# Cross-attention block, two layers and MLP: a transpose of maxima six products later, one tile's rows turned before its low probabilities, one look moved from the stage of values to the fold of keys

### What is the reference?

```python
# x is (4, 512, 512), xf_1 = xf_2 = ctx_2048 is (4, 64, 512)
# D, H, K, F = 512, 16, 128, 2048
def _cross_attention(q_in, kv_in, wq, bq, wk, bk, wv, bv, wo, bo, bias_k, bias_v):
    qh = (q_in @ wq + bq).reshape(b, q_len, H, K)
    kh = (kv_in @ wk + bk).reshape(b, t, H, K)
    vh = (kv_in @ wv + bv).reshape(b, t, H, K)
    kh = jnp.concatenate([kh, bias_k], axis=1)      # one more key and value per head
    vh = jnp.concatenate([vh, bias_v], axis=1)
    logits = jnp.einsum('bqhk,bthk->bhqt', qh, kh) / scale
    weights = jax.nn.softmax(logits, axis=-1)
    ctx = jnp.einsum('bhqt,bthk->bqhk', weights, vh).reshape(b, q_len, H * K)
    return ctx @ wo + bo

def _forward(x, xf_1, xf_2, ...):
    x = x + _cross_attention(_layer_norm(x, ln1_scale, ln1_offset), xf_1, ...)
    x = x + _cross_attention(_layer_norm(x, ln2_scale, ln2_offset), xf_2, ...)
    h = _layer_norm(x, ln_mlp_scale, ln_mlp_offset)
    return x + jax.nn.gelu(h @ w_fc1 + b_fc1, approximate=False) @ w_fc2 + b_fc2
```

### Which lines change?

`max_turn` of the third set of maxima goes from before the second group's first six products of the first tile to behind them; `max_spread` goes behind the other six. The transposing DMA of the fourth tile's rows is issued before that of the first tile's low probabilities instead of behind it. Six looks instead of five are taken in the fold of keys: one is taken after head 7, and the stage of values starts with look 6 in place of look 5.

```diff
-M_LOOKS = 5
+M_LOOKS = 6
...
                 for i in range(1, T):
                     turn_hi(base + i - 1)
+                    if i == 1:
+                        turn_rows(base + 3)
                     turn_lo(base + i - 1)
...
-                    if i + 2 < T:
+                    if 1 < i < T - 2:
                         turn_rows(base + i + 2)
...
                     if h == 3:
                         look_mag(l, 0)
-                    if h % 2 and h > GH:
-                        look_mag(l, (h - GH) // 2 + 1)
+                    if h % 2 and h >= GH - 1:
+                        look_mag(l, (h - GH + 1) // 2 + 1)
...
                 logits_of(base, 0)
+                logits_of(base, 1, range(C // 2))
                 pe.wait_ge(s_qkb, H * (l + 1))
                 max_turn(4 + 3 * l, gm_layer(l) + 4, 3, vw_max_bank)
-                logits_of(base, 1, range(C // 2))
+                logits_of(base, 1, range(C // 2, C))
                 max_spread(4 + 3 * l, 3, vw_max_bank)
-                logits_of(base, 1, range(C // 2, C))
                 vw(l, 0, 8)
```

### Where does the old version spend its time?

One profiled execution on the slowest core, in us unless ns is written; L12 is line 12 of the kernel. 1 busy time (PEld: TensorE's weight loads), 2 busy tenths in 40 slices (PEclk: granted clock), 3 DMA queues, 4 the chain that ended last, 5 costly groups with the idle time before them and its releaser, 6 DMA issues.

```text
span 924.6 us, 12112 instructions
## 1 busy us (share of the span) xinstructions
PE 910.0 (98%) x4185; PEld 478.1 (52%) x4185; DVE 602.8 (65%) x1001; ACT 384.4 (42%) x1012; POOL 378.6 (41%) x394
## 2 busy tenths in 40 slices
PE   8999999999999999999999999999999999999998
PEld 6888434444445788833444444444444444444443
DVE  5988888887766898878888886666543243232112
ACT  2483375565553166257565555544212111111111
POOL 0491115455441690110746774266635335341111
PEclk9999999999999999999999999999999999999999
DMA  9936424355877614501345486710011111001001
GB/s 325 349 103 190 109 57 101 71 92 118 194 178 185 214 57 142 160 19 35 69 79 103 84 191 169 230 21 15 11 57 13 23 46 23 12 11 46 1 1 46
DMA packets 147522, 91.35 MB, mean 99 GB/s; under 512 B 120450, under 2 KB 121090, under 8 KB 146436
## 3 DMA queue, kind: packets, MB, share of 16 engines
q1 hardware_dynamic: 146884, 89.94, 37.2%
q10 hardware_dynamic: 576, 0.62, 0.2%
HBM read 56.99 MB, written 4.19 MB: 66 GB/s over the span
## 4 chain that ended last, share of the span: by engine, by line
PE 74%; DVE 8%; issue 7%; DMA 5%; POOL 4%; ACT 2%; SPq 0%; DVEq 0%; POOLq 0%
PE kvp L1241 17%; PE pair L1256 17%; PE acc L1226 15%; PE pair L1204 14%; PE pair L1160 5%; PE kvp L1138 3%; DMA ls<-w_dram 3%; DVE mx L722 3%; POOL x L468 2%; PE acc L1150 1%; ACT ls L623 1%; DMA vreg<-weights_dram 1%; DVE mw L820 1%; DVE qk_bias L737 1%; PE kvp L1181 1%
## 5 line engine op out<-in xcount | busy, mean ns | idle before, releaser
L1071 DVE SCALAR_TENSOR_TENSOR qk_bias<-qk_bias,up 128x512 f16<-128x512 f32 x64 | 72.9, 1139 | 191.9 <-POOL qk_bias L544 191.9
L1256 PE MATMUL pair<-mreg,qk_bias 128*128 128x512 f16 x768 | 176.1, 379 | 0.2 <-DVE qk_bias L1071 0.2
L1204 PE MATMUL pair<-mreg,hT 128*128 128x512 f16 x768 | 172.1, 379 | 2.5 <-DMA hT<-xs 2.5
L688 ACT ACTIVATE qk_bias<-kvp,vec,dn_f 128x512 f32<-128x512 f32 x64 | 49.7, 777 | 209.2 <-PE kvp L1241 208.8
L1241 PE MATMUL kvp<-mreg,vreg 128*128 128x512 f16 x576 | 132.2, 379 | 0.0
L623 ACT ACTIVATE ls<-ls,ntop 128x64 f32<-128x64 f32 x512 | 125.2, 333 | 0.0
L1204 PEld LDWEIGHTS pair<-mreg,hT 128*128 128x128 f16 x768 | 74.3, 98 | 96.0 <-issue 4.4
L1256 PEld LDWEIGHTS pair<-mreg,qk_bias 128*128 128x128 f16 x768 | 74.9, 98 | 91.3 <-DVE qk_bias L1071 1.4
L1226 PE MATMUL acc<-vreg,pt_hi 128*128 128x512 f16 x512 | 115.7, 379 | 0.5 <-DMA pt_hi<-ph 0.5
L544 POOL TENSOR_SCALAR qk_bias<-qk_bias,up 128x512 f16<-128x512 f32 x64 | 45.6, 712 | 165.0 <-ACT qk_bias L688 164.6
L478 POOL TENSOR_TENSOR ls<-ls,tot 128x1024 f32<-128x1024 f32 x32 | 61.2, 1912 | 74.6 <-DVE tot L894 74.6
(11 more groups left out here) (130 smaller groups left out, 1212.9 us busy)
## 6 DMA issues: line engine op xcount, KB each, us to landing
vreg<-weights_dram SPq DMA_DIRECT2D x48, 512.0 KB, 5.8
ls<-w_dram SPq DMA_DIRECT2D x32, 256.0 KB, 3.0
mreg<-weights_dram SPq DMA_DIRECT2D x15, 512.0 KB, 5.4
x<-x_dram SPq DMA_DIRECT2D x4, 1024.0 KB, 5.8
vreg<-w_dram SPq DMA_DIRECT2D x4, 1024.0 KB, 5.5
mreg<-w_dram SPq DMA_DIRECT2D x4, 1024.0 KB, 7.1
y_dram<-x SPq DMA_DIRECT2D x16, 256.0 KB, 2.1
qk_bias<-rows_dram SPq DMA_DIRECT2D x2, 256.0 KB, 6.2
```

The costliest lines, as they stand in the source:

```text
L1071: v.scalar_tensor_tensor(gh[:, slot, 1], g32[:, slot], up[:, UP_G:UP_G + 1], gh[:, slot, 0], ALU.mult, ALU.subtract).then_inc(s_g, 1)
L1204: last = t_.matmul(pairs[slot][:, grp * BLK:(grp + 1) * BLK], hT[:, slot, half * C + c, :], m16[:, grp * GH:(grp + 1) * GH, b, c, mhalf, : ...
L1256: last = t_.matmul(pairs[q // 2][:, (q % 2) * BLK:(q % 2 + 1) * BLK], gh[:, f % 2, half, q * P:(q + 1) * P], w[:, whalf], start=(f == 0 an ...
```

### How long did it take before?

| | |
|---|---|
| time, median of 3 runs | 928.31 us (928.2 to 928.93) |
| profiled execution: its own time, its span | 926.36 us, 924.6 us |
| TensorE products, busy | 910.0 us (98%), 4185 instructions |
| VectorE, busy | 602.8 us (65%) |
| ScalarE, busy | 384.4 us (42%) |
| GpSimd, busy | 378.6 us (41%) |
| granted TensorE clock | 1.0 (mean over the span) |

### Did it help?

Run time stayed within half a per cent, down by 0.43%.

The changed kernel took 924.77 us (median of 17 runs, 923.40 to 927.99) beside 928.48 us for the kernel before: ratio 0.9957, 95% interval 0.9946 to 0.9967, so about 4.0 us faster (3.1 to 5.0). The two medians differ by 3.7 us.

The account below looks back on a forecast made before the run. The prediction took TensorE to bound the kernel, busy 910.0 of 924.6 us. Removing the transpose's wait in both layers, 2 x 1.4 = 2.8 us, was to bring 928.3 to 925.5 us, range 924.3 to 927.3.

Parts of the forecast that it names:

- TensorE's waits alone decide the end: Whole kernel: TensorE is busy 910.0 of 924.6 us, so only a wait that falls or appears can move the end.
- The look takes 0.68 us out ahead of the maximum, so the wait goes entirely: Stage of values: the moved look takes a 0.68 us reduction out ahead of VectorE's last maximum, so the transpose's wait vanishes.
- The sum, 2 x 1.4 = 2.8 us: Both layers: 1.4 us of transpose wait saved in each, 2.8 us off, 928.3 to 925.5 us.
- The evictions follow TensorE, and the banks come free in time: Products with output weights start about 1.35 us earlier per layer; evictions that waited for TensorE follow, banks free in time.
- the way to no gain that the prediction named: Scale chain only some 0.1 us earlier, evictions lag, TensorE stalls for banks, 1.3 us per layer given back: 928.6 us.
- The look added after the eighth head costs nothing: Fold of keys: VectorE idles 0.40 us before the next head's chunks and again before the one after, and catches up.
- Turning the fourth tile's rows earlier buys nothing, and the wait for the fifth tile's rows neither grows nor shrinks: Tile logits: no gain by itself; the following wait, 2.5 us for both layers, moves with TensorE at unchanged size.
- the chain runs through GpSimd's additions: Fifth tile's rows hang on GpSimd's five additions of 7.38 us, behind a chain starting at the third tile's logits' end.

### Why was the prediction right in direction and short in size?

**The main cause.** The change is faster because TensorE, which bounds the kernel, no longer stands still at a transpose that needs VectorE's last maximum. Before, it waited there 1.41 us in the first layer and 1.45 us in the second; after, not at all, since six products that need nothing late run in that time. The stage from the values to the first product with the output weights falls from 34.99 and 35.03 us to 33.32 us in both layers: 3.38 us in the traces, of 3.6 to 4.0 us measured in two series of runs (intervals 2.5 to 5.0). The rest lies within the intervals, and no run isolates it.

**TensorE's waits alone decide the end.** This held in kind, though a wait cost more than it showed, as the sum below tells. With the transpose alone moved the kernel took 0.9968 of the time before, with the look alone moved 0.9978, with the whole change 0.9957 and 0.9961. In the traces the two waits of 2.86 us fell to 0.29, to 1.38 and to nothing, and the two stages got shorter by 2.90, 1.48 and 3.38 us.

**The look takes 0.68 us out ahead of the maximum, so the wait goes entirely.** This held, and the look was needed for it: with the transpose moved but the look left, 0.29 us of wait stayed in the second layer of the one execution that was traced, none in the first; with both moved, none stayed. Measured from the start of the values, the last maximum comes 0.74 and 0.69 us earlier after the change than before.

**The sum, 2 x 1.4 = 2.8 us, was too small.** This is the step that missed: it took the idle time shown for what the wait costs, and the stages gave 3.38 us. Three terms lie in the stage. The idle time itself is 2.86 us. Next, twelve products that follow each other at 0.216 us (24 in 5.18 us) and start at 98.83 us would hand over at 101.42 us, yet the transpose started at 102.99 us: 1.57 us lost where the profile counts 1.41 us as idle, because the last product ahead of a wait is shown for its full 0.379 us, of which 0.163 us are otherwise covered by the next one. The profile models the ends of products, so the loss is read from the starts. In the second layer it is 1.62 us for 1.45 us. The Trainium skill says the same in "TensorE: Matmul & The Clock Gate", "Step-by-step: what each phase is for": the drain of one matmul overlaps the fill of the next, and an isolated one can't hide it; the trace agrees, with 0.16 and 0.17 us at the two breaks. Last, before, six products stood between the spread and the products with the output weights and took 1.40 us instead of 6 x 0.216 = 1.30 us; now the f32 products follow the spread at once, which saves another 0.10 us per layer. What costs the 0.10 us isn't shown; it is not the change from f16 to f32 as such, as the f32 transpose behind the eighteen f16 products starts without it (103.62 - 99.73 = 3.89 us, 18 x 0.216). That makes 1.57 + 0.10 = 1.67 us and 1.62 + 0.10 = 1.72 us, as the stages show (1.67 and 1.71 us). The parts fit the same terms. With the look alone moved, break and handover stay, and the stages shorten by the idle time alone, 0.91 and 0.57 us; with the transpose alone moved, the second layer keeps 0.29 us of wait and its break, and shortens by 1.27 us, within 0.01 us of 1.16 us of idle time and 0.10 us of handover.

**The evictions follow TensorE, and the banks come free in time.** The banks did; the first eviction did not quite follow. Counted from the start of the first layer's values, the products with the output weights start 1.67 us earlier (34.99 to 33.32 us), the first eviction only 1.19 us earlier (107.40 - 71.20 = 36.20 us, 107.12 - 72.11 = 35.01 us). It waited for TensorE before and waits for VectorE's scale after, and that comes only 0.27 us earlier (106.29 - 71.20, 106.93 - 72.11). The next eviction of ScalarE is 1.67 us earlier again. From the first product with the output weights to the third tile's logits it is 34.28 us before (106.19 to 140.47) and 34.27 us after (105.43 to 139.70). So the way to no gain that the prediction named, a late scale, lagging evictions and then a stall for banks, came half true: the first eviction lagged, but TensorE did not stall, though a stall came nearer: VectorE's idle time ahead of its second eviction fell from 1.74 to 0.53 us.

**The look added after the eighth head costs nothing.** This held: from the tenth head of the fold, where the moved look falls, to the start of the values TensorE takes 15.11 us in both layers, before (56.09 to 71.20, 347.11 to 362.22) and after (57.00 to 72.11, 346.71 to 361.82), and so in the traces of all the other kernels that were run.

**Turning the fourth tile's rows earlier buys nothing, and the wait for the fifth tile's rows neither grows nor shrinks.** The first half held, the second did not quite. The earlier rows took away a small wait that the prediction had not seen (the fourth tile's logits started 10.49 us after the third's, 150.96 - 140.47, and after the change 10.36 us), and the wait for the fifth tile's rows grew by about as much, from 1.19 to 1.33 us. In the second layer the fourth tile started 10.36 us after the third before the change too (431.53 to 441.89), so there was nothing to take away. The fifth tile starts 22.21 us after the third before and 22.22 us in the kernel with and without the earlier rows: its time is set from the end of the third tile's logits, past TensorE. That the chain runs through GpSimd's additions was read from the trace and not tried by a run.

### What carries over to other kernels?

Where the engine that bounds a kernel waits for a short chain on another engine, put work that needs nothing late in front of the wait, and reckon the gain as idle time plus what the broken stream of products costs, here 0.16 us at the wait and 0.10 us at a handover to other products that fell away. Two cures of one wait don't add: alone the moved transpose and the moved look gave 2.90 and 1.48 us, together 3.38 us. And a wait that is removed ahead of another one whose release hangs on something earlier only moves into that one.

### What did the runs show that was not expected?

A tiny VectorE instruction in the fold (`msc`, 128x4) takes 0.23 us or 1.33 us; in the longer case it ends with an addition that GpSimd starts in the same moment. Beside the product of GpSimd that starts with it in the shorter case it isn't held. Timeline of the kernel before, first layer:

```profile
54.16 0.23 DVE L810 TENSOR_SCALAR msc<-vec,up 128x4 f32<-128x4 f32 x1
54.17 0.71 POOL L483 TENSOR_SCALAR ph<-vreg,vec 128x512 f32<-128x512 f32 x1
```

And the kernel after, where TensorE waits for it:

```profile
54.20 1.33 DVE L812 TENSOR_SCALAR msc<-vec,up 128x4 f32<-128x4 f32 x1
54.22 1.29 POOL L491 TENSOR_TENSOR crow<-crow,ph 128x512 f32<-128x512 f32 x1
...
56.03 1.13 PE L1162 MATMUL pair<-mreg,vreg 128*128 128x256 f32 x4 [0.59 <-DVE mreg L770]
```

VectorE's instruction ends with GpSimd's addition, and TensorE pays 0.59 us. In the first layer this hit the kernel after in both its traces and the kernel with the look alone moved, not the other three; in the second layer it hit the kernel before, the kernel after in its first trace and the kernel with the transpose alone moved. It isn't the moved look that brings it: the look comes behind it (57.65 us in the kernel after), and the kernel that leaves out only the earlier rows has the look moved and was hit here in neither layer. That kernel was hit at the same instruction for the first heads instead, 1.21 and 1.20 us, and TensorE waited 1.19 and 0.78 us behind it. GpSimd's work there starts when weights land (35.12 us before, 33.45 us after), so which layer is hit seems to come and go with the loads; no run isolates that. The Trainium skill, "SBUF — State Buffer", "Who interferes with whom", calls the port pair that VectorE and GpSimd share an exclusive lock for a whole instruction and counts `tensor_scalar` among the operations that can want it; the trace agrees in that the two ends coincide (55.53 and 55.51 us), but not every `tensor_scalar` beside GpSimd is held up: the one at 54.16 us wasn't.

The start of the kernel scatters too: the first product of the fold began between 34.59 and 37.99 us in six profiled executions and the first layer's values between 70.96 and 74.95 us, though up to the moved look these kernels do not differ. A single pair of profiles therefore can't size a change of 3 us by their spans; the stages can.
